# A register load moved up in each step of the edge-counting stage

## What was changed

In each of the 80 groups VectorE's load of `base` stands right behind the keys, ahead of whatever else the slot holds, instead of right ahead of the addition.

```diff
                         if g + 2 < GROUPS:
                             key_columns(hot_key[(g + 2) % RING], g + 2).then_inc(keys_ready, 1)
+                        base = dve.value_load(base_i[0:1, ds(g, 1)], min_val=0, max_val=NP - WIN)
                         if t == 0 and slot == 1:
                             dve.wait_ge(b_done, KD)
...
                         if slot == (6 if t >= 1 else 7):
                             project_out(t)
-                        base = dve.value_load(base_i[0:1, ds(g, 1)], min_val=0, max_val=NP - WIN)
                         dve.wait_ge(pairs_ready, g + 1)
                         if g >= 1:
                             dve.wait_ge(pairs_added, g)
                         add_pairs(base, ps_c[:, g % RING, :]).then_inc(pairs_added, 1)
```

## What the kernel has to compute

```python
h = (x @ W).reshape(n, H, C)
s_src = (h * a_src).sum(-1)
s_dst = (h * a_dst).sum(-1)
e = jax.nn.leaky_relu(s_src[src] + s_dst[dst], NEG_SLOPE)
emax = jax.ops.segment_max(e, dst, num_segments=n)
ee = jnp.exp(e - emax[dst])
denom = jax.ops.segment_sum(ee, dst, num_segments=n)
out = jax.ops.segment_sum((ee / denom[dst])[:, :, None] * h[src], dst, num_segments=n)
```

## The kernel as it stood

| what | value |
|---|---|
| median of 3 runs | 1467.38 us (1461.14 to 1471.14) |
| profiled execution | 1469.56 us, of which the span shows 1467.8 us |
| granted TensorE clock, mean | 0.947 |
| busy: TensorE, VectorE, ScalarE, GpSimd | 87%, 61%, 34%, 38% of the span |
| additions to the counts (L459) | 80, from 22.3 to 218.7 us, median 570 ns each |

### Its profile

The page is one execution under the profiler, slowest core; times in us unless marked ns, Lnnn a source line. Parts: engine busy times, 40 slices in busy tenths (PEclk is TensorE's granted clock), DMA queues, the critical chain, the costliest instruction groups (busy, mean ns, idle before and its releaser), DMA issues.

```text
span 1467.8 us, 24338 instructions
## 1 busy us (share of the span) xinstructions
PE 1279.5 (87%) x7040; PEld 1131.3 (77%) x7041; DVE 899.7 (61%) x1802; ACT 506.3 (34%) x1009; POOL 565.0 (38%) x474
## 2 busy tenths in 40 slices
PE   5887787889998798989999992997899999999993
PEld 2544345469998587679999992897899999999993
DVE  5887898988885895658764561343354444444444
ACT  5978871157773276331111110111111111111110
POOL 4000000000000000760037765888987870663872
PEclk9989998999999899999999996898899999999996
DMA  5577400101100010884359866676666662653899
GB/s 203 197 289 296 165 1 6 52 22 37 39 0 1 0 38 17 267 279 153 108 190 410 319 197 232 206 225 213 206 228 210 214 209 95 191 193 126 196 243 325
DMA packets 102550, 242.18 MB, mean 165 GB/s; under 512 B 11665, under 2 KB 45339, under 8 KB 101852
## 3 DMA queue, kind: packets, MB, share of 16 engines
q1 hardware_dynamic: 67388, 136.47, 27.9%
q10 hardware_dynamic: 26784, 73.36, 14.1%
q0 software_dynamic: 8320, 31.63, 7.6%
HBM read 155.22 MB, written 86.19 MB: 164 GB/s over the span
## 4 chain that ended last, share of the span: by engine, by line
PE 35%; POOL 9%; DMA 7%; issue 5%; DVE 1%; POOLq 1%; SPq 0%; DVEq 0%; ACT 0%; ACTq 0%
PE banks L1630 19%; PE banks L1649 9%; POOL w_lo L1500 6%; DMA raw<-in_gWu 4%; POOL w_hi L1484 2%; PE banks L1617 2%; PE banks L1584 2%; DMA raw<-in_gWd 1%; PE banks L1638 1%; PE banks L1602 1%; DMA base_dram<-y 1%; DMA w_hi<-y_dram,place_i 0%; DMA y_dram<-y 0%; SPq L1378 0%; PE banks L1593 0%
## 5 line engine op out<-in xcount | busy, mean ns | idle before, releaser
L1500 POOL TENSOR_TENSOR w_lo<-raw,w_hi 128x768 fp32r<-128x768 f32 x162 | 301.8, 1863 | 181.0 <-PE banks L1630 90.1
L1630 PE MATMUL banks<-w_hi,x_hi 128*128 (+1 forms) x828 | 298.9, 361 | 51.4 <-POOL w_lo L1500 46.9
L1754 ACT CAST x_hi<-banks 128x384 fp32r<-128x384 f32 x140 | 67.3, 481 | 661.2 <-issue 200.7
L1630 PE MATMUL banks<-w_lo,x_hi 128*128 (+1 forms) x828 | 286.1, 346 | 0.0
L1630 PE MATMUL banks<-w_hi,x_lo 128*128 (+1 forms) x828 | 285.4, 345 | 0.0
L1630 PEld LDWEIGHTS banks<-w_hi,x_hi 128*128 128x128 f32 x828 | 161.2, 195 | 53.7 <-issue 52.0
L904 PEld LDWEIGHTS banks_a<-h,weights 128*128 128x128 f32 x1200 | 181.0, 194 | 20.8 <-DVE weights L1051 16.0
L904 PE MATMUL banks_a<-h,weights 128*128 128x194 f32 (+1 forms) x1200 | 183.9, 314 | 14.4 <-DVE weights L1051 13.7
L1630 PEld LDWEIGHTS banks<-w_lo,x_hi 128*128 128x128 f32 x828 | 161.5, 195 | 0.0
L1630 PEld LDWEIGHTS banks<-w_hi,x_lo 128*128 128x128 f32 x828 | 161.1, 195 | 0.1
L1484 POOL TENSOR_SCALAR w_hi<-raw 128x768 fp32r<-128x768 f32 x162 | 145.2, 896 | 3.1 <-DMA raw<-in_sWu 3.1
(11 more groups left out here) (261 smaller groups left out, 2115.4 us busy)
## 6 DMA issues: line engine op xcount, KB each, us to landing
list_dram<-h SPq DMA_DIRECT2D x5, 4656.0 KB, 14.0
x_row<-list_dram ACTq DMA_DIRECT2D x52, 388.0 KB, 3.8
raw<-in_gWg SPq DMA_DIRECT2D x96, 192.0 KB, 2.7
raw<-in_gWu SPq DMA_DIRECT2D x96, 192.0 KB, 3.5
raw<-in_gWd SPq DMA_DIRECT2D x48, 384.0 KB, 3.3
y_dram<-y ACTq DMA_DIRECT2D x48, 384.0 KB, 3.6
y_dram<-h SPq DMA_DIRECT2D x5, 1536.0 KB, 17.3
x_row<-xh_dram ACTq DMA_DIRECT2D x20, 384.0 KB, 3.8
```

The source lines that it names most:

```text
L1500: nc.gpsimd.tensor_tensor(w_lo[:, b, q * D:(q + 1) * D], r, hi.bitcast(F32), ALU.subtract).then_inc(piece_cut, 1)
L1630: last = nc.tensor.matmul(ps[:, 0:I], rows[b][:, k, :], piece(buffer, w, k, which * I, I), start=(k == 0 and m == 0), stop=(k == KD - 1 an ...
L1754: nc.scalar.copy(x_hi[b][:, 3 * part:3 * part + 3, :], ps_x[:, 0:I]).then_inc(x_hi_ready, 1)
```

## A guess before measuring

VectorE was taken to bound the counting stage. About 21 us leaving it, less 2 to 4 us for ScalarE and the first tile, left 18 us off: 1449 us forecast, range 1440 to 1461 us.

## Timing with the edit

Faster: a run takes 1.7% less time than it did.

The changed kernel takes 1443.93 us (median of 6 runs, 1438.79 to 1448.02) against 1469.06 us before (median of 6, 1461.14 to 1471.14): a ratio of 0.9834, with a 95% interval of 0.9805 to 0.9863. That is faster by 1.7%. The profiled execution's span is 1443.1 us after 1467.8 us.

The account below looks back on a forecast made before the run.

Parts of the forecast that it names:

- What bounds the stage: Counting stage: VectorE sets the pace; TensorE and ScalarE both wait for it, ScalarE for 27.9 us through products lacking keys.
- The main cause: 18 groups with score products: register read only after the products finish, VectorE empty 0.84 to 1.50 us each, 15 to 27 us.
- Waits put down to TensorE: Ahead of the counting additions: most of the 10.6 us put down to TensorE, of 25.6 us waits together, is the load's.
- Early and late loads: Score-product groups: idle time ahead of the addition is 1.50 us early in the stage and 0.84 us late in it.
- The sum: Counting stage: about 21 us expected to leave VectorE, from 18 groups' gaps and the waits before the addition.
- the deduction: Counting stage: 2 to 4 us taken off for ScalarE's 27.9 us limit and the first tile's wait for weights, leaving 18.
- The way to a slower kernel: Every group's early load waits for keys; some 18 groups gain 0.84 us gaps, 15 us, to 1482 us; slower chance 0.04.

## Looking back

### Why the prediction was right, and where it was short

**What bounds the stage.** The prediction said that VectorE sets the pace of the counting stage, and that TensorE itself waits for VectorE's keys. That holds. In the kernel before, the products waited for keys (total us, times, longest):

```profile
PE ps_c L342 <- DVE hot_key L453: 30.8, 34, 2.0
```

VectorE's busy time in the stage is the same before and after (160.08 and 160.03 us); only its idle time went, by 22.1 us, and the stage became 22.17 us shorter. The kernel went from 1469.06 to 1443.93 us, a ratio of 0.9834 (0.9805 to 0.9863).

**The main cause.** In 18 of the 80 groups VectorE also takes score products. There, before the change, its queue waited until they were finished and only then read the register with the window's place, and VectorE stood empty for 0.83 to 1.52 us, 21.7 us in all. That is what the prediction said, and it is shown from two sides. With the load moved up in those 18 groups alone the kernel took 1447.85 us, and the stage lost 18.4 of the 22.2 us. With the load left at its old place in all 80 groups, and only the wait for the products put behind it, the kernel took 1448.39 us, and the gap ahead of the addition fell from 1.50 to 0.14 us all the same. So it is the order of a wait and a load in one queue that leaves the load's time bare; a load issued while the engine has work that outlasts it costs nothing. The remaining 3.8 us of the full change come in the main from other groups, which the prediction had not counted: five gaps behind the row normalising (3.6 us), where the queue waits for a reciprocal ahead of the load, and one of 0.85 us behind the copy of the bias row, less the small waits told of below.

**Waits put down to TensorE.** The prediction took most of the 10.6 us that the profile gives to TensorE for the load's own. That holds for all of it: with the changed order the profile shows no such wait, though TensorE's program is the same. About 7 us of it stood in groups with score products and 3.6 us in the five gaps behind the normalising. In those the product that an addition needs had been made before. One of them, from the timeline of the kernel before:

```profile
88.76 0.84 PE L342 MATMUL ps_c<-hot_key,hot_src 128*128 128x400 bf16 x4
...
92.11 0.16 DVE L473 RECIPROCAL rstd<-std 128x2 f32<-128x2 f32 x1
...
92.69 0.84 PE L342 MATMUL ps_c<-hot_key,hot_src 128*128 128x400 bf16 x4
...
93.78 0.57 DVE L459 TENSOR_TENSOR counts<-ps_c,counts 128x400 f32 x1 [0.65 <-PE ps_c L342]
```

The product begun at 92.69 us is for two groups later; the one that this addition needs is two products older and had ended at 89.60 us. From the end of the reciprocal (92.27) to the addition are 1.51 us, as much as in the other long gaps, and the rest of the normalising fills part of them. The profile names the event that came last, and it has no row for a register load.

**Early and late loads.** The prediction priced a bare load at 0.84 to 1.50 us without a reason for the two sizes. The long ones come from the ten transfers that clear DRAM tables beside the stage: with those put off to its end, the bare gap in every group with score products was 0.83 or 0.84 us, and the change was worth 12.8 us in the stage in place of 22.2. It is not any heavy transfer that does this. In the kernel before, the first such gap falls into the loading of two weight matrices from DRAM, which moved about 375 to 420 GB/s from 50 to 51 us, and it is a short one; the next line shows a gap beside the clearing transfers, which moved about 400 GB/s:

```profile
50.98 0.58 DVE L459 TENSOR_TENSOR counts<-ps_c,counts 128x400 f32 x1 [0.84 <-PE ps_c L342]
...
70.10 0.58 DVE L459 TENSOR_TENSOR counts<-ps_c,counts 128x400 f32 x1 [1.50 <-PE ps_c L342]
```

The one kind brings data into on-chip memory, the other reads it from there; whether the direction makes the difference, or something else in which they differ, no run here shows. The Trainium skill, in "DMA: Bandwidth & Descriptors", section "Latency and other measured facts", puts the floor of a `tensor_load` at about 600 ns; the bare gap of 0.83 us, which holds the register load and the issue of the addition behind it, lies above that floor, as it should if the load is one of that kind.

**The step that was short.** The sum said 21 us off VectorE, and then took 2 to 4 us off for ScalarE and for the first tile's wait, which left 18. VectorE lost 22.1 us of idle time, close to the 21, and the stage became shorter by all of it: the deduction was the term with the wrong size, as it should have been nothing. (The whole kernel gained 25.1 us; the rest lies behind the stage and within the spread of the runs.) That the 21 came so close is in part luck, as two omissions nearly cancel: of the 21.7 us in the groups with score products about 2.5 us stayed, and the other groups gave over 4 us that were not counted. ScalarE's wait for products fell from 27.9 to 8.3 us, so it did not come to bound the stage (158.38 us busy in 174.37). As the stage begins and ends with VectorE's own additions, idle time taken out of VectorE could only come back as other idle time on VectorE. That is where the small losses are: the addition still follows the end of the products by 0.14 us (18 times, about 2.5 us), 1.8 us of "issue" stand ahead of seven additions, and the eviction of the projection waits 1.4 us for TensorE in the first tile, where it waited 0.6. These losses are 5.1 us (2.5 + 1.8 + 0.8); the gaps of before were 26.4 us (10.8 + 10.6 + 4.2 + 0.8), and the first tile's wait for the bias row was shorter by 0.9 us (8.3 and 7.4 us), which it also varies by without the change, so 22.2 us should have gone, and 22.1 us was measured. The three largest of the "issue" waits (0.41, 0.41 and 0.36 us) have a place in common: they stand where the keys come late, right behind the statistics, while the clearing transfers run, and there 0.97 us of keys do not quite cover a long load. VectorE's timeline of the changed kernel shows such a group:

```profile
74.80 0.97 DVE L453 TENSOR_SCALAR hot_key<-column_ids,keys 128x400 bf16<-128x400 f16 x4
76.18 0.58 DVE L459 TENSOR_TENSOR counts<-ps_c,counts 128x400 f32 x1 [0.41 <-issue]
```

With the transfers put off until the stage is over, the changed order had no such gap.

**The way to a slower kernel.** The prediction's other side was that an early load waits for the keys to drain, which would open a gap of 0.84 us in some 18 further groups. It did not come about: in the changed kernel a group without such extra work still takes 1.41 us from addition to addition, and the evicting ones have no gap. VectorE's timeline after, an evicting group and one without extra work:

```profile
95.09 1.01 DVE L498 SCALAR_TENSOR_TENSOR h<-ps_h,again,b_w 128x768 f32<-128x768 f32 x1
96.02 0.57 DVE L459 TENSOR_TENSOR counts<-ps_c,counts 128x400 f32 x1
96.50 1.02 DVE L453 TENSOR_SCALAR hot_key<-column_ids,keys 128x400 bf16<-128x400 f16 x4
97.43 0.57 DVE L459 TENSOR_TENSOR counts<-ps_c,counts 128x400 f32 x1
```

### What to carry to other kernels

Look for register loads that stand behind a wait in the same queue: such a load leaves the engine empty for its whole time, here 0.83 us each, and 1.50 us beside the transfers that cleared DRAM tables. Issue it while the engine still has enough work queued (about 1 us of keys covered it here, all but 0.41 us at most beside those transfers), or put the wait behind it; either closed the gap here to 0.14 us. In a timeline the sign is a gap of always the same length behind a small operation that the queue waits for, put down to "issue", to the operation itself, or to some engine that had long been done.

### What the hardware showed that was not expected

- The same register load from on-chip memory stood bare for 0.83 us without transfers and for 1.48 to 1.52 us while transfers from on-chip memory to DRAM moved some 400 GB/s, but for 0.84 us while loads from DRAM moved about as much (375 to 420 GB/s from 50 to 51 us). VectorE's additions hardly changed: between 60 and 145 us their median was 574 ns in the changed kernel with the clearing transfers beside them and 570 ns with the transfers put off. The Trainium skill, in "SBUF — State Buffer", section "SBUF: two separate sides", says that engine ports and those of DMA do not contend; the additions agree. By which path a register load goes, no run here shows.
- TensorE's granted clock between 80 and 120 us was 0.83 on average in the kernel before, so part of that stretch ran at the lower of its two levels (1.2 and 2.4 GHz): from 73 to 82 us TensorE was busy for 5.2 of 9 us, and from 82 to 89 us the granted clock was 0.66. Between 80 and 120 us after the change it was 0.98. For the gain it is a by-product: TensorE's busy time in the stage fell from 162.62 to 153.17 us, but VectorE had not been waiting for it, and with the clearing transfers put off the change gained 12.8 us at a granted clock of 1.00 with either order.
